# Second layer of a two-layer kernel: new queue orders on all engines, K/V bias through a picked-row product, residual through the MLP weights

## The chip, the cores and the metric

The kernel runs on one core of one Trainium2 chip. The metric is the device time in microseconds (us) of one execution; lower is better. The first layer is left as it is; the whole change lies in the second.

## What is computed

Layer 0 is group norm, attention over 32x32 positions and a projection on 16 images of 256 channels. Layer 1, the one that is changed, computes on its result, cut to what matters:

```python
pos = depthwise_conv3x3(x, conv_w)
x = x + pos + conv_b                       # x1; channels last from here
xw = windows of 15x15 (padded to 45x45)    # attention inside each window
qkv = xw @ wqkv.T + bqkv                   # 8 heads of 32
q, k = softplus(l2_normalize(q)), softplus(l2_normalize(k))
kv = einsum('bhnd,bhne->bhde', k, v) * SCALE
ksum = sum(k) + EPS
out = einsum(q, kv) / einsum(q, ksum)
x = out + x                                # x2
x = x + ((x @ wfc1.T + bfc1) @ wfc2.T + bfc2)
```

## The kernel before, in words

Everything is f32. A product that must be exact is made of three fast ones (fp32r): each operand is split into an upper part (`_u`, a cast) and a lower part (`_l`, the difference), and upper*upper, upper*lower, lower*upper are summed. fc1 and fc2 are folded at the start into one 256x256 matrix (`m_u`, `m_l`) and one bias (`mlp_bias`).

Layer 1 runs a software pipeline over the 16 images. In the code of image b the engines make q, k, v and the window states of image b, finish image b-1 (divide, add, MLP, output) and prepare x1 of image b+1 (convolution, reordering into windows, split). The order of each engine's work in one image is written out by hand; each engine walks its own list and waits on semaphores.

- TensorE (PE) walks `PRODUCTS1`. Each entry fills one of three PSUM slots (`SLOTS1 = 3`), in turn, and waits until the entry three places before has been emptied. `kv` u (`kv_products`) gives K and V of two token tiles in 12 products of 512 columns (the last, u = 4, has one tile and 6); `q` t gives one half of the channels in 12; `norm` the sums of squares of q; `den` and `num` (`attend`) the denominators and numerators of image b-1; `state` (`state`) the window states of image b; `mlp` (`mlp`) 12 products each for image b-1. `kv` and `q` wait for x1_l of the image, `mlp` for both halves of x2_l, `state` for softplus(k).
- ScalarE (ACT): `pad` and `begin_conv` start the convolution, `q_parts` empties a q slot, `k_square`, `k_rnorm`, `k_softplus` are its steps in the chain of K, `q_ln_norm`, `q_rnorm`, `q_softplus` those of q, `reciprocal` is 1/den as exp(-ln), `upper_x2` casts x2, `upper_x1` puts x1 of image b+1 into window order in five copies and casts it, `reorder` puts the result into image order in five copies. `upper_x1` writes the window buffer from which `add_attention` reads x1 of image b-1, so it waits (`x2_ready`) until both `add_attention` of the image are done.
- VectorE (DVE): `add_bias` empties the kv slots and adds the bias, `convolve` does the eight taps of one channel half as eight dependent instructions, `k_norms` and `k_normalise` are its steps in the chain of K, `weighted` is num/den, `split_v` and `tables` serve the states, `finish` adds MLP product, bias and x2.
- GpSimd (POOL): ten operations of 128x1024 for each image: `clamp_q`, `normalise_q`, `add_attention`, `lower_x2`, `lower_x1`, two of each.
- SyncE issues the load of an image (`load`) and the store of a result (`store`).

The chain of K in an image: the last kv product, `add_bias`, `k_square` (ACT), `k_norms` (DVE), `k_rnorm` (ACT), `k_normalise` (DVE), `k_softplus` (ACT), `state` (PE).

Of the kernel before, what the change touches and what calls it, by code (L numbers as in the profile page):

```python
# [898 lines left out]
def orders(image, windows):  # L899

    image = image.rearrange("p (r c) -> p r c", c=SIDE)
    for band in range(2):
# [16 lines left out]
PRODUCTS1 = [("kv", 0), ("kv", 1), ("q", 0), ("kv", 2), ("kv", 3), ("q", 1), ("kv", 4), ("norm", 0),  # L919
             ("den", 0), ("norm", 1), ("den", 1), ("num", 0), ("num", 1), ("state", 0), ("state", 1),  # L920
# [8 lines left out]
def layer1(nc, y, vectors, taps, wqkvT, kv_bias, fc1, fc2T, out):  # L929
# [11 lines left out]
    LIFT = 2.0 ** 20  # L941
    PAD = P - 1
# [6 lines left out]
    with ExitStack() as ctx:  # L949
# [14 lines left out]
        kvb = sb("kvb", [P, 2 * C])  # L964
        head_ones = sb("head_ones", [P, P])
        head_scale = sb("head_scale", [P, P])
# [45 lines left out]
        waited = sem("l1_waited")  # L1012
        tapped = [sem("l1_tapped0"), sem("l1_tapped1")]

        def for_images(eng, image):

            image(0, 0, Slots(slots, products1(True), 0), first=True)
            image(1, 1, Slots(slots, products1(False), U0))
            with eng.Fori(1, B // 2 - 1) as i:
                for p in range(2):  # L1020
                    image(i * 2 + p, p, Slots(slots, products1(False), U0 + U + p * U - 2 * U, i, 2 * U))
            before = U0 + U + (B // 2 - 2) * 2 * U
            image(B - 2, 0, Slots(slots, products1(False), before))
            image(B - 1, 1, Slots(slots, products1(False), before + U), last=True)
# [9 lines left out]
        def _(sp):  # L1034
# [24 lines left out]
            def image(b, p, sl, first=False, last=False):  # L1059
# [10 lines left out]
        def _(pe):  # L1070
            def product(o, left, right):
                terms = [(l, r) for (lu, ll), (ru, rl) in zip(left, right) for l, r in ((lu, ru), (lu, rl), (ll, ru))]
                for n, (l, r) in enumerate(terms):
                    mm = nc.tensor.matmul(o, l, r, start=(n == 0), stop=(n == len(terms) - 1))  # L1074
                return mm
# [28 lines left out]
            def kv_products(sl, b, u):  # L1104

                pe.wait_ge(x1_l_ready, CT * (b + 1))
                to = sl["kv", u]
                if needed(to.emptied):
                    pe.wait_ge(to.free, to.emptied)
                o = to.tile  # L1110
                for i, (_, first_, tokens) in enumerate(TILES[2 * u:2 * u + 2]):
                    n = slice(first_, first_ + tokens)
                    mm = product(o[0:tokens, i * HALF:(i + 1) * HALF],
                                 [(x1_u[:, k, n], x1_l[:, k, n]) for k in range(CT)],
                                 [(w_u[:, k, C:], w_l[:, k, C:]) for k in range(CT)])
                mm.then_inc(to.full, 1)
# [58 lines left out]
            def image(b, p, sl, first=False, last=False):  # L1175
# [22 lines left out]
        def _(act):  # L1198
# [28 lines left out]

# [37 lines left out]
            def k_square(sl, b):  # L1265
                act.wait_ge(k_added, NT * (b + 1))
                if needed(9 * b):
                    act.wait_ge(kv_ready, 9 * b)
# [14 lines left out]
            def reciprocal(sl, images, t):  # L1283
# [3 lines left out]
                if needed(ORDERS * CT * (images - 1)):  # L1287
                    act.wait_ge(out_ready, ORDERS * CT * (images - 1))
# [9 lines left out]
            def reorder(sl, images, m):  # L1298
# [16 lines left out]
            for t in range(CT):  # L1315
                upper_x1(0, 0, None, t)
            act.wait_ge(consts, 1)

            def image(b, p, sl, first=False, last=False):
                if not last:  # L1320
                    pad(b + 1, 0)
                    pad(b + 1, 1)
                    begin_conv(b + 1, 0)
                q_parts(sl, b, 0)
                q_parts(sl, b, 1)
                k_square(sl, b)
                if not last:
                    begin_conv(b + 1, 1)
                q_ln_norm(sl, b, 0)
                if not first:  # L1330
                    reciprocal(sl, b, 0)
                q_ln_norm(sl, b, 1)
                k_rnorm(b)
                q_rnorm(b, 0)
                if not first:
                    reciprocal(sl, b, 1)
                k_softplus(b)
                if not first:
                    upper_x2(b, 0)
                    upper_x2(b, 1)  # L1340
                q_softplus(sl, b, 0, first)
                q_rnorm(b, 1)
                if not last:
                    upper_x1(b + 1, 1 - p, sl, 0)
                    upper_x1(b + 1, 1 - p, sl, 1)
                q_softplus(sl, b, 1, first)
                if not first:
                    reorder(sl, b, 0)
# [10 lines left out]
        def _(dve):  # L1359
# [18 lines left out]
            def add_bias(sl, b, u):  # L1378
# [5 lines left out]
                for i, (n, (_, _, tokens)) in enumerate(tiles):  # L1384
                    at_ = i * HALF
                    nc.vector.tensor_tensor(k_in[0:tokens, n, :], src[0:tokens, at_:at_ + C], kvb[0:tokens, 0:C],
                                            ALU.add).then_inc(k_added, 1)
                    nc.vector.tensor_tensor(
                        v1[0:tokens, n, :, 0:P], src[0:tokens, at_ + C:at_ + 2 * C].rearrange("p (t d) -> p t d", t=CT),
                        kvb[0:tokens, C:].rearrange("p (t d) -> p t d", t=CT), ALU.add).then_inc(  # L1390
# [69 lines left out]
            def finish(sl, images, m):  # L1460

                it = sl["mlp", m]
                dve.wait_ge(it.full, it.filled)
                src = it.tile
                nc.vector.scalar_tensor_tensor(out=x2[:, m, :], in0=src[:], scalar=mlp_bias[:, m:m + 1], in1=x2[:, m, :],  # L1465
                                               op0=ALU.add, op1=ALU.add).then_inc(it.free, 1)

# [4 lines left out]
            dve.wait_ge(w_in, 6 * DMA)  # L1472
            nc.vector.tensor_copy(w_u[:], w_f).then_inc(w_split, 1)
            dve.wait_ge(w_split, 1)
            nc.vector.tensor_tensor(w_l[:], w_f, w_u[:].bitcast(F32), ALU.subtract).then_inc(w_split, 1)
            convolve(0, 1, range(8))
            dve.wait_ge(mlp_made, 1)
            for m in range(CT):
# [6 lines left out]
            dve.wait_ge(w_split, 7)  # L1485
            dve.sem_inc(w_ready, 1)

            def image(b, p, sl, first=False, last=False):
                add_bias(sl, b, 0)
                if not last:  # L1490
                    convolve(b + 1, 0, (0, 1))
                add_bias(sl, b, 1)
                if not last:
                    convolve(b + 1, 0, (2, 3))
                add_bias(sl, b, 2)
                if not last:
                    convolve(b + 1, 0, (4, 5))
                add_bias(sl, b, 3)
                add_bias(sl, b, 4)
                if not last:  # L1500
                    convolve(b + 1, 0, (6, 7))
                k_norms(b)
                split_v(sl, b)
                if not last:
                    convolve(b + 1, 1, (0, 1))
                k_normalise(b)
                if not first:
                    weighted(sl, b, 0)
                    weighted(sl, b, 1)
                if not last:  # L1510
                    convolve(b + 1, 1, range(2, 8))
                tables(sl, b, 0)
                tables(sl, b, 1)
                if not first:
                    finish(sl, b, 0)
                    finish(sl, b, 1)
# [4 lines left out]
            for m in range(CT):  # L1521
                finish(tail_slots, B, m)

        @block.gpsimd
        def _(pool):
# [26 lines left out]
            for tile, value in ((head_ones, 1.0), (head_scale, SCALE)):  # L1552
# [5 lines left out]
                                              pattern=[[HD, P // HD], [0, HD]], channel_multiplier=-1))  # L1558
            const(nc.gpsimd.memset(unlift[:], 0.5 * math.log(LIFT)))
            const(nc.gpsimd.memset(tiny[:], 1e-30))  # L1560
            pool.sem_inc(consts, 1)
# [32 lines left out]
            def image(b, p, sl, first=False, last=False):  # L1594
# [60 lines left out]
```

## Time and profile before

| | us |
|---|---|
| median of 3 runs | 3013.3 (3012.98 to 3013.32) |
| the profiled execution, its time | 3013.95 |
| its span | 3012.2 |
| layer 1 in it: first kv product to the end | 2121.5 to 3012.2 |
| busy PE, ACT, DVE, POOL over the span | 2654.4, 1937.8, 1916.4, 1856.7 |

The span is that of the profile; all durations of the rows below come from this one execution. Of layer 1 the first image, fourteen like ones and the last can be told apart; image 9 (b = 9), whose first kv product starts at 2604.34, stands for the like ones. A duration is that of one instruction; on ACT and DVE the next one starts some 0.1 us before the last has ended, so chains are better read from start to start.

### The profile page before, as it was taken

The numbers are of one execution on the slowest core, as the hardware profiler recorded it, in microseconds if no ns is written. First come the engines' busy times: TensorE is split into PE (matmuls) and PEld (weight loads), VectorE is DVE, ScalarE is ACT, GpSimd is POOL, SyncE is SP. The second block draws the span as 40 slices with busy tenths as digits, with TensorE's granted clock in tenths as the row PEclk, the third lists the DMA queues.
The fourth block names the chain that finished last, engine by engine and source line by source line (L and its number), as shares of the span: only waits on it lengthen the run. The fifth ranks groups of instructions, "written<-read, shape, count | busy, mean of one in ns | idle before, by whom it ended". The sixth has DMA issues, their size and how long they took to land. (4 is left out here: it accounts for less than half of the span.)

```text
span 3012.2 us, 36894 instructions
## 1 busy us (share of the span) xinstructions
PE 2654.4 (88%) x12136; PEld 2111.9 (70%) x12136; DVE 1916.4 (64%) x2013; ACT 1937.8 (64%) x2104; POOL 1856.7 (62%) x810
## 2 busy tenths in 40 slices
PE   4999999999999999999999999995698988989897
PEld 3777777777777777777777777774476777777676
DVE  3655646556465564655646556453788898888983
ACT  3666666666666666666666666663467677676764
POOL 2677677776777767777677776775235344453444
PEclk8999999999999999999999999997798989989899
DMA  3124222242222422224222242222010111101100
GB/s 98 43 65 111 70 63 70 64 110 70 63 70 65 109 70 63 70 60 114 70 63 70 61 112 70 49 70 83 15 43 29 42 42 42 42 28 42 42 29 29
DMA packets 56128, 189.35 MB, mean 63 GB/s; under 512 B 8083, under 2 KB 10390, under 8 KB 56086
## 3 DMA queue, kind: packets, MB, share of 16 engines
q1 hardware_dynamic: 56086, 188.80, 23.2%
q8 instruction: 25, 0.41, 0.1%
q14 instruction: 17, 0.14, 0.0%
HBM read 54.55 MB, written 33.55 MB: 29 GB/s over the span
## 5 line engine op out<-in xcount | busy, mean ns | idle before, releaser
L812 POOL TENSOR_TENSOR p_l<-p_f,p_u 128x1024 fp32r<-128x1024 f32 x512 | 1222.2, 2399 | 571.0 <-ACT p_u L531 568.8
L526 ACT ACTIVATE p_f<-slot 128x1024 f32<-128x1024 f32 x512 | 524.6, 1025 | 474.7 <-PE slot L379 471.4
L646 DVE TENSOR_REDUCE neg_max<-slot 128x1 f32<-128x1024 f32 x512 | 598.1, 1214 | 133.6 <-PE slot L352 132.9
L531 ACT CAST p_u<-p_f 128x1024 fp32r<-128x1024 f32 x512 | 537.6, 1050 | 16.2
L352 PE MATMUL slot<-key,qry 128*128 128x512 f32 x1024 | 315.7, 411 | 84.2 <-DVE yt L679 27.0
L398 PE MATMUL av<-p_l,v_on 128*128 128x512 f32 x1024 | 332.2, 406 | 43.4 <-POOL p_l L812 42.5
L377 PE MATMUL slot<-qry,key 128*128 128x512 f32 x1024 | 328.3, 402 | 14.8 <-DVEq L717 11.0
L393 PE MATMUL av<-p_u,v_on 128*128 128x512 f32 x1024 | 332.7, 406 | 5.2 <-DVE o_n L664 5.2
L1567 POOL TENSOR_SCALAR q_w<-q_w 128x1024 f32<-128x1024 f32 x32 | 88.4, 2765 | 403.0 <-ACT q_w L1247 403.0
L395 PE MATMUL av<-p_u,v_lo 128*128 128x512 f32 x1024 | 327.5, 401 | 0.0
L379 PE MATMUL slot<-qry,key 128*128 128x512 f32 x1024 | 321.9, 395 | 0.0
L352 PEld LDWEIGHTS slot<-key,qry 128*128 128x128 f32 x1024 | 183.4, 190 | 176.3 <-ACT p_f L526 39.0
L1373 DVE SCALAR_TENSOR_TENSOR conv<-y_pad,tap,conv 128x1024 f32<-128x1024 f32 x224 | 288.1, 1286 | 16.0 <-ACT conv L1212 11.2
L398 PEld LDWEIGHTS av<-p_l,v_on 128*128 128x128 f32 x1024 | 190.8, 191 | 110.1 <-POOL p_l L812 67.6
L377 PEld LDWEIGHTS slot<-qry,key 128*128 128x128 f32 x1024 | 191.8, 191 | 62.5 <-DVEq L717 11.6
L395 PEld LDWEIGHTS av<-p_u,v_lo 128*128 128x128 f32 x1024 | 195.7, 191 | 46.3
L379 PEld LDWEIGHTS slot<-qry,key 128*128 128x128 f32 x1024 | 194.7, 190 | 46.7
L393 PEld LDWEIGHTS av<-p_u,v_on 128*128 128x128 f32 x1024 | 183.6, 190 | 54.5 <-issue 10.1
L1144 PE MATMUL slot<-v,k_w 128*128 128x130 f32 x512 | 92.3, 347 | 117.5 <-ACT k_w L1281 117.5
L504 ACT ACTIVATE qk_u<-slot,vecs 128x1024 fp32r<-128x1024 f32 x64 | 71.4, 1116 | 170.2 <-PE slot L304 170.2
L664 DVE COPY o_n<-av 64x1024 f32<-64x1024 f32 x64 | 77.9, 1217 | 158.4 <-PE av L398 158.0
L1144 PEld LDWEIGHTS slot<-v,k_w 128*128 128x128 f32 x512 | 86.8, 257 | 120.9 <-ACT k_w L1281 119.6
(172 smaller groups left out, 5018.6 us busy)
## 6 DMA issues: line engine op xcount, KB each, us to landing
qry<-qk_u SPq DMA_DIRECT2D x128, 256.0 KB, 4.8
key<-qk_u SPq DMA_DIRECT2D x128, 256.0 KB, 4.7
xt<-in_x SPq DMA_DIRECT2D x16, 1024.0 KB, 7.0
yt<-in_x SPq DMA_DIRECT2D x16, 1024.0 KB, 4.9
key<-qk_l SPq DMA_DIRECT2D x64, 256.0 KB, 5.0
qry<-qk_l SPq DMA_DIRECT2D x64, 256.0 KB, 4.5
layer_out<-yt SPq DMA_DIRECT2D x16, 1024.0 KB, 4.8
y_in<-layer_out SPq DMA_DIRECT2D x16, 1024.0 KB, 4.9
```

The source lines that it names most:

```text
L352: mm = nc.tensor.matmul(out[:, n], qry1[:, h % HEADS0, i * P:(i + 1) * P], key1[:, h % HEADS0, n], start=True, stop=True)
L377: nc.tensor.matmul(out[:, n], key1[:, h, jj], qry1[:, h, n], start=True, stop=False)
L379: mm = nc.tensor.matmul(out[:, n], key2[:, s, jj], qry2[:, s, n], start=False, stop=True)
L393: nc.tensor.matmul(av[:, n], upper, p_u[:, r, n], start=(j == 0), stop=False)
L395: nc.tensor.matmul(av[:, n], lower, p_u[:, r, n], start=False, stop=False)
L398: mm = nc.tensor.matmul(av[:, n], upper, p_l[:, r, n], start=False, stop=(j == JT - 1))
L526: nc.scalar.activation(p_f[:, g % WHOLE_RING, :], src[:], ACT.Exp, scale=SCALE).then_inc(it.free, 1)
L531: nc.scalar.copy(p_u[:, g % RING, :], p_f[:, g % WHOLE_RING, :]).then_inc(p_u_ready, 1)
L646: nc.vector.tensor_reduce(neg_max[:, i:i + 1], src[:], AX.X, ALU.max, negate=True).then_inc(it.free, 1)
L812: nc.gpsimd.tensor_tensor(p_l[:, g % RING, :], p_f[:, g % WHOLE_RING, :], p_u[:, g % RING, :].bitcast(F32), ALU.subtract).then_inc(p_l_rea ...
L1144: mm = nc.tensor.matmul(o[:, at_:at_ + P + 2], k_w[:, n, t * P:(t + 1) * P], v, start=(i == 0), stop=(i == len(mine) - 1))
L1373: nc.vector.scalar_tensor_tensor(out=image_view(to), in0=y_pad[:, t, dy:dy + SIDE, dx:dx + SIDE], scalar=tap[:, t, 3 * dy + dx:3 * dy + dx ...
```

## The change

1. The bias of K and V is added in PE: before the 6 products of a token tile one more product of 512 columns (`row_pick`, two rows of ones, times `kvb_rows`, the bias in an upper and a lower part) begins the sum. What empties the slot is then a plain copy (`copy_kv`), for u = 0, 2, 4 on DVE and for u = 1, 3 on ACT.
2. The identity is added to the folded MLP matrix, so that the MLP product holds the residual. `finish` on DVE is gone; `reorder` on ACT reads the PSUM slot and adds the bias in its five instructions, which were copies from SBUF.
3. The order of all lists is new: PE makes all kv, then q, den, norm; ACT takes the K steps early and moves `pad` and `begin_conv` to the image before; DVE has the first two taps of the image after next ahead of `tables` 2; POOL has `add_attention` 0 and `lower_x2` 0 ahead of the second `clamp_q`.
4. Waits and set-up follow from that.

```diff
-PRODUCTS1 = [("kv", 0), ("kv", 1), ("q", 0), ("kv", 2), ("kv", 3), ("q", 1), ("kv", 4), ("norm", 0),
-             ("den", 0), ("norm", 1), ("den", 1), ("num", 0), ("num", 1), ("state", 0), ("state", 1),
+PRODUCTS1 = [("kv", 0), ("kv", 1), ("kv", 2), ("kv", 3), ("kv", 4), ("q", 0), ("q", 1), ("den", 0), ("den", 1),
+             ("norm", 0), ("num", 0), ("norm", 1), ("num", 1), ("state", 0), ("state", 1),
              ("mlp", 0), ("mlp", 1), ("state", 2)]
...
+                    nc.tensor.matmul(o[0:tokens, i * HALF:(i + 1) * HALF], row_pick[:, 0:tokens], kvb_rows[:],
+                                     start=True, stop=False)
                     mm = product(o[0:tokens, i * HALF:(i + 1) * HALF],
                                  [(x1_u[:, k, n], x1_l[:, k, n]) for k in range(CT)],
-                                 [(w_u[:, k, C:], w_l[:, k, C:]) for k in range(CT)])
+                                 [(w_u[:, k, C:], w_l[:, k, C:]) for k in range(CT)], begun=True)
...
# upper_x1 (ACT)
-                    it = sl["kv", (NT - 1) // 2]
-                    act.wait_ge(it.free, it.filled)
+                    it = sl["q", 1]
+                    act.wait_ge(it.full, it.filled)
...
+            def copy_kv(sl, b, u):
+                it = sl["kv", u]
+                act.wait_ge(it.full, it.filled)
+                src = it.tile
+                if needed(b):
+                    act.wait_ge(kv_ready, 9 * b)
+                    act.wait_ge(k_rn, 6 * b)
+                for i, (n, (_, _, tokens)) in enumerate(list(enumerate(TILES))[2 * u:2 * u + 2]):
+                    at_ = i * HALF
+                    nc.scalar.copy(k_in[0:tokens, n, :], src[0:tokens, at_:at_ + C]).then_inc(k_added, 1)
+                    nc.scalar.copy(
+                        v1[0:tokens, n, :, 0:P],
+                        src[0:tokens, at_ + C:at_ + 2 * C].rearrange("p (t d) -> p t d", t=CT)).then_inc(
+                            it.free if i else v_added, 1)
...
# reorder (ACT)
-                act.wait_ge(it.free, it.filled)
-                for image_, windows in orders(res[:, m, :], x2[:, m, :]):
-                    nc.scalar.copy(image_, windows).then_inc(out_ready, 1)
+                act.wait_ge(it.full, it.filled)
+                for image_, windows in orders(res[:, m, :], it.tile[:]):
+                    nc.scalar.activation(image_, windows, ACT.Identity, bias=mlp_bias[:, m:m + 1]).then_inc(out_ready, 1)
+                act.wait_ge(out_ready, ORDERS * (CT * (images - 1) + m + 1))
+                act.sem_inc(it.free, 1)
...
# ACT, one image, after
+                copy_kv(sl, b, 1)
+                copy_kv(sl, b, 3)
+                k_square(sl, b)
                 q_parts(sl, b, 0)
+                k_rnorm(b)
                 q_parts(sl, b, 1)
+                if not first:
+                    reciprocal(sl, b, 0)
+                    reciprocal(sl, b, 1)
+                q_ln_norm(sl, b, 0)
                 if not last:
                     begin_conv(b + 1, 1)
+                k_softplus(b)
                 q_ln_norm(sl, b, 1)
                 if not first:
                     upper_x2(b, 0)
+                q_rnorm(b, 0)
+                if not last:
+                    upper_x1(b + 1, 1 - p, sl, 0)
+                if not first:
                     upper_x2(b, 1)
                 q_rnorm(b, 1)
                 if not last:
                     upper_x1(b + 1, 1 - p, sl, 1)
+                if not last and not nearly:
+                    pad(b + 2, 0)
+                    pad(b + 2, 1)
+                    begin_conv(b + 2, 0)
+                q_softplus(sl, b, 0, first)
+                if not first:
+                    reorder(sl, b, 0)
                 q_softplus(sl, b, 1, first)
                 if not first:
                     reorder(sl, b, 1)
...
# DVE, one image, after
+                copy_kv(sl, 0)
                 if not last:
                     convolve(b + 1, 0, (2, 3))
+                copy_kv(sl, 2)
                 if not last:
+                    convolve(b + 1, 0, (4,))
+                copy_kv(sl, 4)
+                if not last:
+                    convolve(b + 1, 0, (5,))
+                k_norms(b)
                 if not last:
                     convolve(b + 1, 0, (6, 7))
                 k_normalise(b)
                 if not first:
                     weighted(sl, b, 0)
+                split_v(sl, b)
+                if not first:
                     weighted(sl, b, 1)
                 if not last:
+                    convolve(b + 1, 1, range(8))
                 tables(sl, b, 0)
                 tables(sl, b, 1)
-                if not first:
-                    finish(sl, b, 0)
-                    finish(sl, b, 1)
+                if not last and not nearly:
+                    convolve(b + 2, 0, (0, 1))
                 tables(sl, b, 2)
...
# POOL, one image
                 clamp_q(b, 0)
+                if not first:
+                    add_attention(sl, 1 - p, 0)
+                    lower_x2(b, 0)
                 clamp_q(b, 1)
+                if not first:
+                    add_attention(sl, 1 - p, 1)
                 normalise_q(b, 0)
                 if not first:
-                    add_attention(sl, 1 - p, 0)
-                    add_attention(sl, 1 - p, 1)
-                    lower_x2(b, 0)
                     lower_x2(b, 1)
+                if not last:
+                    lower_x1(b + 1, 1 - p, 0)
                 normalise_q(b, 1)
                 if not last:
-                    lower_x1(b + 1, 1 - p, 0)
                     lower_x1(b + 1, 1 - p, 1)
...
# set-up on DVE, ahead of convolve(0, 1, ...) and of the split of the MLP matrix
+            nc.vector.tensor_copy(kvb_u[:], kvb[:]).then_inc(bias_split, 1)
+            nc.vector.tensor_copy(kvb_rows[0:HALF_ROWS, :], kvb[0:HALF_ROWS, :]).then_inc(bias_split, 1)
...
+            nc.vector.tensor_tensor(kvb_rows[HALF_ROWS:P, :], kvb[HALF_ROWS:P, :], kvb_u[HALF_ROWS:P, :].bitcast(F32),
+                                    ALU.subtract).then_inc(bias_split, 1)
...
+                nc.vector.tensor_tensor(early[m][:, m * P:(m + 1) * P], early[m][:, m * P:(m + 1) * P], ident[:],
+                                        ALU.add).then_inc(mlp_made, 1)
```

## Rows read from the trace of the kernel before

**Rows 1.** Stretches: length, busy (count) of PE, PEld, DVE, ACT, POOL; PE clock, DMA

```profile
2604.34:2658.09 53.75, 46.74 (x246) 39.50 (x244) 47.70 (x56) 37.42 (x52) 24.31 (x10) 0.90 0.11 39
...
2173.80:2926.67 752.87, 652.34 (x3389) 549.29 (x3390) 666.19 (x768) 518.85 (x680) 340.23 (x140) 0.92 0.10 36
```

**Rows 2.** Waits from 2250 on: us in total, times, the longest

```profile
PE slot L1144 <- ACT k_w L1281: 93.2, 14, 7.0
```

**Rows 3.** Timeline of PE in image 9: start, duration, operation

```profile
2618.38 0.39 PE L1074 MATMUL slot<-x_u,w_u 128*128 128x512 f32 x1
...
2622.56 1.88 PE L1126 MATMUL slot<-q_w,head_ones 128*128 128x512 f32 x4
2624.28 2.82 PE L1159 MATMUL slot<-q_s,ks 128*128 128x225 f32 x20
2626.96 1.96 PE L1126 MATMUL slot<-q_w,head_ones 128*128 128x512 f32 x4
...
2644.10 3.83 PE L1144 MATMUL slot<-v,k_w 128*128 128x130 f32 x16 [7.00 <-ACT k_w L1281]
...
2650.93 0.48 PE L1074 MATMUL slot<-x_u,m_u 128*128 128x512 f32 x1
...
2656.61 0.61 PE L1144 MATMUL slot<-v,k_w 128*128 128x130 f32 x4
```

**Rows 4.** Timeline of ACT in image 9 and into the next

```profile
2628.60 1.02 ACT L1289 ACTIVATE x<-slot 128x1024 f32<-128x1024 f32 x1 [0.19 <-ACT q_w L1247]
...
2630.62 1.09 ACT L1247 ACTIVATE q_w<-slot,tiny 128x1024 f32<-128x1024 f32 x1
...
2639.77 2.12 ACT L1279 ACTIVATE k_w<-k_w 128x2304 f32<-128x2304 f32 x1 [4.18 <-DVEq L1427]
...
2643.96 1.03 ACT L1296 CAST x_u<-x 128x1024 fp32r<-128x1024 f32 x1
...
2649.97 1.45 ACT L1221 COPY x1wa<-x 128x450 f32<-128x450 f32 x5
...
2654.86 1.05 ACT L1258 ACTIVATE q_w<-q_w 128x1024 f32<-128x1024 f32 x1
...
2656.99 2.74 ACT L1305 COPY res<-x 128x450 f32<-128x450 f32 x10
2659.63 2.00 ACT L1204 COPY y_pad<-y_in 128x1024 f32<-128x1024 f32 x2
2661.66 1.21 ACT L1212 ACTIVATE conv<-y_in,vecs,centre 128x1024 f32<-128x1024 f32 x1
...
2666.82 1.12 ACT L1235 ACTIVATE q_f<-slot,vecs 128x1024 f32<-128x1024 f32 x1 [3.95 <-PE slot L1074]
```

**Rows 5.** Timeline of POOL in image 9

```profile
2628.60 2.77 POOL L1567 TENSOR_SCALAR q_w<-q_w 128x1024 f32<-128x1024 f32 x1 [24.45 <-ACT q_w L1247]
...
2641.22 4.68 POOL L1579 TENSOR_TENSOR x<-x1wa,x 128x1024 f32<-128x1024 f32 x2 [4.22 <-DVE x L1458]
```

**Rows 6.** Timeline of DVE in image 9 (two rows) and in the last image

```profile
2634.75 2.33 DVE L1421 TENSOR_TENSOR knw<-knw,krn 128x72 f32<-128x72 f32 x1
2637.12 2.56 DVE L1424 TENSOR_TENSOR k_w<-k_in,knw 128x2304 f32<-128x2304 f32 x1
...
2954.18 0.23 DVE L1421 TENSOR_TENSOR knw<-knw,krn 128x72 f32<-128x72 f32 x1
```

**Rows 7.** Timeline of PE after idle stretches: first image, and the tail

```profile
2121.53 0.74 PE L1074 MATMUL slot<-w_u,x_u 128*113 128x512 f32 x1 [9.26 <-POOL x_l L1583]
...
2127.19 0.40 PE L1074 MATMUL slot<-w_l,x_u 128*113 128x512 f32 x1
...
2974.72 1.28 PE L1144 MATMUL slot<-v_cut,k_w 128*128 128x130 f32 x10
...
2997.61 0.80 PE L1074 MATMUL slot<-x_u,m_u 128*128 128x512 f32 x1 [8.41 <-POOL x_l L1588]
...
3001.11 0.40 PE L1074 MATMUL slot<-x_u,m_l 128*128 128x512 f32 x1
```

More of the change, by code:

```diff
@@ L1057, in _, with image @@
             load(1)
-            def image(b, p, sl, first=False, last=False):
+            def image(b, p, sl, first=False, last=False, nearly=False):
                 if not isinstance(b, int) or b + 2 < B:
@@ L1070, in _, with product @@
         def _(pe):
-            def product(o, left, right):
+            def product(o, left, right, begun=False):
                 terms = [(l, r) for (lu, ll), (ru, rl) in zip(left, right) for l, r in ((lu, ru), (lu, rl), (ll, ru))]
                 for n, (l, r) in enumerate(terms):
-                    mm = nc.tensor.matmul(o, l, r, start=(n == 0), stop=(n == len(terms) - 1))
+                    mm = nc.tensor.matmul(o, l, r, start=(n == 0 and not begun), stop=(n == len(terms) - 1))
                 return mm
@@ L1173, in mlp, with image @@
                 mm.then_inc(to.full, 1)
-            def image(b, p, sl, first=False, last=False):
+            def image(b, p, sl, first=False, last=False, nearly=False):
                 for what, i in products1(first):
@@ L1316, in _, with image @@
                 upper_x1(0, 0, None, t)
+            for t in range(CT):
+                pad(1, t)
+            begin_conv(1, 0)
             act.wait_ge(consts, 1)
[L1319 to L1323, printed above, removed]
+            def image(b, p, sl, first=False, last=False, nearly=False):
+                copy_kv(sl, b, 1)
+                copy_kv(sl, b, 3)
+                k_square(sl, b)
                 q_parts(sl, b, 0)
+                k_rnorm(b)
                 q_parts(sl, b, 1)
-                k_square(sl, b)
+                if not first:
+                    reciprocal(sl, b, 0)
+                    reciprocal(sl, b, 1)
+                q_ln_norm(sl, b, 0)
                 if not last:
                     begin_conv(b + 1, 1)
-                q_ln_norm(sl, b, 0)
-                if not first:
-                    reciprocal(sl, b, 0)
+                k_softplus(b)
                 q_ln_norm(sl, b, 1)
[L1333 to L1337, printed above, removed]
                 if not first:
                     upper_x2(b, 0)
+                q_rnorm(b, 0)
+                if not last:
+                    upper_x1(b + 1, 1 - p, sl, 0)
+                if not first:
                     upper_x2(b, 1)
-                q_softplus(sl, b, 0, first)
                 q_rnorm(b, 1)
                 if not last:
-                    upper_x1(b + 1, 1 - p, sl, 0)
                     upper_x1(b + 1, 1 - p, sl, 1)
+                if not last and not nearly:
[5 more added lines that the diff above has]
+                    reorder(sl, b, 0)
                 q_softplus(sl, b, 1, first)
                 if not first:
-                    reorder(sl, b, 0)
                     reorder(sl, b, 1)
@@ L1477, in _ @@
             dve.wait_ge(mlp_made, 1)
+            dve.wait_ge(consts, 1)
+            for m in range(CT):
+                nc.vector.tensor_tensor(early[m][:, m * P:(m + 1) * P], early[m][:, m * P:(m + 1) * P], ident[:],
+                                        ALU.add).then_inc(mlp_made, 1)
+            dve.wait_ge(mlp_made, 3)
             for m in range(CT):
@@ L1485, in _, with image @@
             dve.wait_ge(w_split, 7)
+            dve.wait_ge(bias_split, 3)
             dve.sem_inc(w_ready, 1)
[L1488 to L1492, printed above, removed]
+            convolve(1, 0, (0, 1))
+            def image(b, p, sl, first=False, last=False, nearly=False):
+                copy_kv(sl, 0)
                 if not last:
                     convolve(b + 1, 0, (2, 3))
-                add_bias(sl, b, 2)
+                copy_kv(sl, 2)
                 if not last:
-                    convolve(b + 1, 0, (4, 5))
-                add_bias(sl, b, 3)
-                add_bias(sl, b, 4)
+                    convolve(b + 1, 0, (4,))
[3 more added lines that the diff above has]
+                k_norms(b)
                 if not last:
                     convolve(b + 1, 0, (6, 7))
[L1502 to L1505, printed above, removed]
                 k_normalise(b)
```

46 lines of the change are left out of this document (24 added, 22 removed).

## The prediction

> **What bounds the kernel now.** I read the stretches by engine first. Image 9 takes 53.75 us and images 1 to 14 take 752.87, that is 53.78 each [rows 1]. No engine fills it: DVE 47.7, PE 46.7, ACT 37.4, POOL 24.3. The bound is a circle of waits. The list of waits names the largest one of PE: the states wait for softplus(k), 14 times, 7.0 us at the longest [rows 2]. In the timeline PE stands until 2644.10, goes on at half clock, and begins the MLP at 2650.93 [rows 3]. So the chain of K, 39.8 us long from the image's start at 2604.34, looks like the bound. Beside it lies a second circle, on POOL. It starts 24.3 us into the image with the first clamp (2628.60), has ten operations of 24.3 us together and 4.2 us of wait for `weighted` [rows 1, 5]. From 2641.22 two adds and two `lower_x2`, 2.34 each, end at 2650.6, and the MLP begins at 2650.93: it had only just been released. Then come `normalise_q` 1 and two `lower_x1` of 2.4 each, to 2657.8, and the next image's first product stands at 2658.09. Both circles close at the same place. Taking 7 us out of one of them gives nothing by itself; what counts is what the new order does to POOL.
>
> **The new image, worked out.** Times in us after the image's first kv product.
>
> PE. 18 products from 2618.38 to 2622.56 give 0.232 each; `norm` is 1.72, `den` 2.68 [rows 3]. All kv with their nine new products are 63, 14.6; q is 24, 5.6; two `den` 5.4; `norm` 0 1.7. So `norm` 0 ends at 27.3, seen elsewhere at 27.5. Before, it ended at 20.0 (2624.28). The nine new products themselves are 2.1 of that; no row shows one, and I take them as the fp32r products of the same 512 columns they join. At the rate of `norm`, 1.72 for four passes of 512, they would be 1.8 dearer; at nothing, 2.1 cheaper.
>
> Chain of K. kv 4 ends at 14.6 and is copied by 15.2. `k_square` 2.1 to 17.4; DVE's reduce and max, 2.6 and 0.2, to 20.1; `k_rnorm` behind `q_parts` 0, to 20.8; taps 6 and 7 to 22.7; then `k_normalise`. Its small operation took 2.33 beside a POOL operation and 0.23 without one [rows 6]; POOL is idle here, so it is 3.8 in all (2.56 of it the product), to 26.5. K would be ready 9 us sooner than now (35.4).
>
> ACT, which is now in the way. The eight copies of u = 1 and u = 3 lie in its idle time before `k_square`. Between 1024 columns (1.00 for a pad) and 2304 (2.12) a column costs 0.9 ns, so 256 are some 0.35, 1.4 for four; at twice that K is 1.4 later, and it has 3.8 to spare before ACT takes it at 30.3 (below), so they cost nothing. `q_parts` 1 ends at 22.9. Two reciprocals at 2.02 (2628.60 to 2630.62), the second held by `den` 1 until 25.8, end at 27.9; `q_ln_norm` 0 with its hand-over 1.3, to 29.15; `begin_conv` 1.15, to 30.3; `k_softplus` 4.2 (2639.77 to 2643.96), to 34.5; `q_ln_norm` 1 to 35.8; `upper_x2` 0 to 36.85 [rows 4]. PE ends `num` 1 at 34.5, so the states start at once: the 7.0 us wait is gone, and the states, at full clock, end at 38.7.
>
> POOL. Clamp 0 29.15 to 31.9; add 0 to 34.25; now `lower_x2` 0 stands in the queue and waits for ACT's cast until 36.85 (2.6 idle), to 39.2; clamp 1 to 41.95; add 1 to 44.3; `normalise_q` 0 to 46.7 [rows 5]. Behind add 1 waits `upper_x1` 0 on ACT, since it overwrites what the add reads: 44.3 to 46.75 (2.44, half of 2649.97 to 2654.86 [rows 4]). Behind that stands `upper_x2` 1, to 47.8. Only then `lower_x2` 1, 47.85 to 50.2. `lower_x1` 0, `normalise_q` 1, `lower_x1` 1 follow, to 57.4.
>
> PE again. The MLP needs both `lower_x2`: it starts at 50.3, not at 46.6 as now. PE stands from 38.7 to 50.3, 11.6 us, in place of the 7.0. Two MLP products 5.7, `state` 2 1.5: 57.5. To this the clock is added. After 9.26 us of idle time 13 products of 512 columns took 5.66 (2.6 more than at 0.232), after 8.41 nine took 3.50 (1.4 more) [rows 7]. I take 2.0, between them: 59.5. Nothing excludes a smaller loss; nil is the lower bound here, and then ACT decides (next).
>
> ACT's end. From 47.8: `q_rnorm` 1 to 48.85, `upper_x1` 1 to 51.3 (DVE's eight taps, 35.9 to 46.4, are not late), two pads 2.0 and `begin_conv` 1.2 to 54.5, `q_softplus` 0 2.1 to 56.7, `reorder` 0. That one was 1.3 (half of 2.64). It now reads PSUM with a bias, as the activation of 1.12 does where a copy from SBUF takes 1.0 [rows 4]: 0.07 to 0.12 for each of five, and 0.2 until its own end is seen, so 1.9: 58.6. It empties the slot that the next kv 0 needs. So the next image starts at the last of 57.4 (POOL), 58.7 (ACT), 57.5 to 60.1 (PE by its clock). I take 59.4, 5.6 more than 53.78; bounds 58.7 and 60.1. After that nothing on ACT or DVE holds kv 1 or kv 2: `reorder` 1 ends 3.1 into the next image and kv 1 starts at 3.2.
>
> The Trainium skill (ScalarE: Activation LUTs, "What ACT_TABLE_LOAD costs") says that each pointer operand of an ACTIVATE adds about 93 ns. By that figure the five instructions cost 0.47 more and ACT's bound would be 58.7 or 58.8, the same sum as by the rows.
>
> Freed work. `finish` (2 x 1.28) and two of five `add_bias` leave DVE, about 5.2 us; DVE waits in the circle, so this is worth nothing but in the tail. Dependent small operations of DVE no longer beside POOL gain 2.1 and more; K has slack, so nothing either. The loads and stores of SyncE keep their places: the load is issued after `begin_conv` 1 at 30, is needed at 51, and the transfer ended within 5 us.
>
> **The sum.** Images 1 to 14: 14 x 5.6 = +78.7 (69 to 88). First image: from 2121.53 to 2173.80, 52.3, now. It has no x2 chain; clamp 1 waits for `q_ln_norm` 1 behind `k_softplus`, at 34.5, and it and four operations of 2.4 end at 46.9, so -5.3, but PE then starts image 1 at half clock, +2.0: -3.3 (0 to -5). Set-up: two copies and a subtraction of 512 columns on DVE ahead of channel half 1 of the first convolution, about 0.5 each: +1.5 (0 to 2); the adding of the identity and POOL's new constants lie beside the wait for that x1. Last image: without `begin_conv` and `upper_x1`, `lower_x2` 1 ends at 47.95 and the image at 57.2, against 49.2 now (2926.67 to just under 2976 [rows 1, 7]): +8.0 (6 to 9). Tail: `finish` of 1.3 goes, `reorder` is 0.3 longer: -1.0. Together +83.9. The profiled execution then has a span of 3012.2 + 83.9 = 3096.1 and, with the 1.75 between its span and its time, 3097.9. That execution lies 0.65 over the median of 3013.3, so I forecast **3097** us, 84 or 2.8% slower. By the bounds of the terms it is 3084 to 3110.
>
> **Rivals.**
>
> *The circle opens* (faster). The mechanism: POOL's operations are slowed now by DVE and run shorter when beside taps alone. PE would then be the bound: 46.7 busy of which 2.5 is lost clock, plus 2.1 and the gaps, 48.8 for an image, -70 us, about 2943. It decides from the point where the 21.05 us from clamp 0 to the end of `lower_x2` 1 shrink to 15.5 with the cold start, or 17.5 without. Against it: the ten operations take 24.31 in the steady image [rows 1], and an add pair of 4.68 ran beside taps already [rows 5]. The Trainium skill (SBUF — State Buffer, "Who interferes with whom") says that a DVE instruction with at most one SBUF input outside the two-port modes does not contend with GpSimd; the taps are such instructions, and by this rule POOL gains nothing. Chance 7%, with all times between 2943 and 3007.
>
> *Nothing moves.* The K chain saves what POOL's late start costs, if ACT's queue lets `upper_x2` pass sooner than I have it: 3013. 5%.
>
> *POOL alone, milder.* The late `norm` 0 moves clamp 0 from 24.3 to 29.15, 4.85, while POOL's idle time falls from 4.7 to 2.6 and 1.2. If the cast of x2 and `reorder` 0 come sooner by the hand-overs and the clock loss is nil, an image takes 55.0 to 57.4: +17 to +51 from fourteen images and about 1 from the rest, 3031 to 3065. 15%.
>
> *Also kv waits.* If the five instructions of `reorder` from PSUM take 0.3 each longer, `reorder` 0 ends at 60 and `reorder` 1 at 5 into the next image, which holds kv 1: 62 for an image, 14 x 8.2 + 10 = +125, 3138. For it: no row shows ACT reading PSUM in window order. Against: the 0.1 above. 8%.
>
> *My forecast*, 3084 to 3110: 65%.
>
> **Range and chances.** To hold 8 in 10 the range takes the forecast, the milder case and the near part of the last: 3035 to 3115. A difference of 0.2%, 6 us, is about what a measurement of this kernel can tell from none. Faster by more 7%, within 5%, slower 88%.
>
> **What the new profile would show.** Period 59.4 between the first kv products. No wait of `state` for softplus(k), but one of some 11.6 us of the MLP's first product for `lower_x2`, with the clock at half in its first 3 to 5 us. Clamp 0 of POOL 29 us into the image, a wait of 2.6 ahead of `lower_x2` 0 and of 1.2 ahead of `lower_x2` 1, both for ACT. `upper_x1` 0 waiting for add 1 on POOL, 5 to 7 us. PE 49 of 59 busy. I am wrong if POOL's ten operations sum to under 20, or if clamp 0 starts before 26.

## The result and the profile after

| | before | after |
|---|---|---|
| median, us | 3013.31 (4 executions, 3012.98 to 3013.97) | 3101.8 (4 executions, 3099.29 to 3105.69) |
| profiled execution: time, span | 3013.95, 3012.2 | 3099.29, 3097.6 |

The ratio is 1.0295 [1.0277, 1.0312]: 88 us slower, where 84 was forecast. Both profiled executions are used for what follows; their spans differ by 85.4.

First the stretches of the kernel after, two like images one behind the other. Columns are those of [rows 1].

```profile
2645.85:2705.90 60.05, 48.84 (x252) 40.37 (x251) 39.30 (x45) 41.06 (x59) 25.17 (x10) 0.89 0.09 35
2586.60:2645.85 59.25, 47.97 (x253) 39.80 (x253) 39.30 (x45) 39.36 (x57) 25.18 (x10) 0.91 0.10 35
2166.64:3004.11 837.47, 680.30 (x3514) 563.37 (x3515) 550.08 (x630) 564.55 (x796) 352.62 (x140) 0.90 0.09 33
```

DVE is 8 us less busy in an image than in [rows 1], PE 1 to 2 us more, POOL 0.9 more, and an image takes 6 us more. Nothing became full; the waits moved. The list of waits (us in total, times, the longest) says where to:

```profile
PE slot L1077 <- POOL x_l L1624: 163.8, 15, 11.3
...
ACT x1wb L1226 <- POOL x L1615: 45.6, 7, 6.5
POOL x_l L1624 <- ACT x_u L1320: 40.3, 27, 1.7
ACT x1wa L1226 <- POOL x L1615: 39.1, 6, 6.5
```

The 93.2 us in which the states waited for softplus(k) [rows 2] are gone. In their place the first MLP product waits fifteen times for `lower_x2` on POOL, 163.8 us. ACT waits for POOL (`upper_x1` for the second add), and POOL for ACT (`lower_x2` for the cast). The timeline of PE over image 8 answers to [rows 3]. Its first kv product stands at 2586.57 (the stretch above was cut at 2586.60):

```profile
2612.31 1.96 PE L1131 MATMUL slot<-q_w,head_ones 128*128 128x512 f32 x4
...
2621.32 2.05 PE L1149 MATMUL slot<-v,k_w 128*128 128x130 f32 x16
...
2624.33 1.50 PE L1149 MATMUL slot<-v,k_w 128*128 128x130 f32 x12
...
2637.11 0.79 PE L1077 MATMUL slot<-x_u,m_u 128*128 128x512 f32 x1 [11.28 <-POOL x_l L1624]
2637.70 0.63 PE L1077 MATMUL slot<-x_l,m_u 128*128 128x512 f32 x1
...
2644.37 0.61 PE L1149 MATMUL slot<-v,k_w 128*128 128x130 f32 x4
...
2645.85 0.47 PE L1116 MATMUL slot<-kvb_rows,row_pick 128*113 128x512 f32 x1
```

The states start at 34.7 us into the image without a wait and at full clock (16 products in 2.05, where it was 3.83). Then PE stands for 11.3 us, and the first MLP products last 0.63 instead of 0.40: they run at the half clock. POOL in the same image, against [rows 5]:

```profile
2615.80 2.76 POOL L1603 TENSOR_SCALAR q_w<-q_w 128x1024 f32<-128x1024 f32 x1 [32.07 <-ACT q_w L1268]
2618.53 3.31 POOL L1615 TENSOR_TENSOR x<-x1wb,x 128x1024 f32<-128x1024 f32 x1
2623.57 2.36 POOL L1624 TENSOR_TENSOR x_l<-x,x_u 128x1024 fp32r<-128x1024 f32 x1 [1.74 <-ACT x_u L1320]
...
2628.63 2.34 POOL L1615 TENSOR_TENSOR x<-x1wb,x 128x1024 f32<-128x1024 f32 x1
...
2634.62 2.36 POOL L1624 TENSOR_TENSOR x_l<-x,x_u 128x1024 fp32r<-128x1024 f32 x1 [1.33 <-ACT x_u L1320]
```

and ACT, against [rows 4]:

```profile
2617.01 2.11 ACT L1303 ACTIVATE k_w<-k_w 128x2304 f32<-128x2304 f32 x1
...
2622.45 1.04 ACT L1320 CAST x_u<-x 128x1024 fp32r<-128x1024 f32 x1 [0.18 <-ACT q_w L1268]
...
2631.07 1.45 ACT L1226 COPY x1wb<-x 128x450 f32<-128x450 f32 x5 [6.51 <-POOL x L1615]
...
2633.50 1.04 ACT L1320 CAST x_u<-x 128x1024 fp32r<-128x1024 f32 x1
...
2643.17 1.71 ACT L1329 ACTIVATE res<-slot,mlp_bias 128x450 f32<-128x450 f32 x5
```

The two belong together. POOL's add 1 ends at 2630.97; only then may ACT run `upper_x1` 0 (2631.07), and the cast of x2 half 1 stands behind it (2633.50), though what it reads was ready at the same 2630.97. POOL waits for that cast (2634.62), and PE for POOL (2637.11).

The 85.4 us by stretch, each cut at the first kv product of an image in both traces; the last image ends with its last `state`. In the kernel before, the first kv product of the last image stands at 2926.43, and [rows 1] cuts 0.24 us later, so its 752.87 is 752.6 here and its 53.78 for an image is 53.76:

| stretch | before | after | difference | forecast |
|---|---|---|---|---|
| up to layer 1 | | | -2.6 | none |
| its set-up | 38.19 | 39.65 | +1.5 | +1.5 |
| first image | 52.3 | 46.27 | -6.0 | -5.3 |
| fourteen images | 752.6 | 837.47 | +84.8 | +78.7, and +2.0 for the cold start |
| last image | 49.6 | 57.9 | +8.4 | +8.0 |
| tail | 36.2 | 35.6 | -0.6 | -1.0 |

The cold start (PE begins that image at half clock, after a wait of 4.39) is visible as one image of 61.49 us, the first of the fourteen; the other thirteen take 59.69 each, in turn 59.27 and 60.20.

### The profile page after: what moved, and what is told of

Same layout as the page of the kernel before. It is cut to its first block and busy times, and to the rows that moved or that the text cites. A ratio compares the mean times of both kernels' runs of the same rounds, so it can differ in the third digit from the quotient of the medians.

```text
span 3097.6 us, 37272 instructions
## 1 busy us (share of the span) xinstructions
PE 2686.5 (87%) x12280; PEld 2131.2 (69%) x12280; DVE 1787.5 (58%) x1858; ACT 1987.2 (64%) x2232; POOL 1871.4 (60%) x815
## 5 line engine op out<-in xcount | busy, mean ns | idle before, releaser
L1077 PE MATMUL slot<-x_u,m_u 128*128 128x512 f32 x128 | 67.6, 528 | 175.0 <-POOL x_l L1624 175.0
L1077 PEld LDWEIGHTS slot<-x_u,m_u 128*128 128x128 f32 x128 | 32.5, 254 | 185.5 <-issue 137.2
```

What stands on the lines that cost most here:

```text
L1077: mm = nc.tensor.matmul(o, l, r, start=(n == 0 and not begun), stop=(n == len(terms) - 1))
```

## The experiments

All were run beside the kernel before, whose medians then were 3013.9 and 3014.3. "Period" is the mean length of the fourteen like images in the profile, from first kv product to first kv product; 53.76 before, 59.82 after.

| kernel | median, us | ratio to before | period |
|---|---|---|---|
| `e2_cast_first` | 3091.08 | 1.0257 [1.0240, 1.0275] | 59.25 |
| `e3_filler` | 3092.23 | 1.0266 [1.0249, 1.0283] | 59.21 |
| `e23_both` | 3089.87 | 1.0261 [1.0241, 1.0280] | 59.18 |
| `e4_reorder_ahead` | 3061.59 | 1.0154 [1.0139, 1.0169] | 56.60 |
| `e5_arithmetic_only` | 3057.61 | 1.0143 [1.0126, 1.0160] | 56.64 |
| `e1_norm_early` | 3175.29 | 1.0532 [1.0516, 1.0547] | 65.33 |
| `v1_new_order` | 3003.15 | 0.9960 [0.9948, 0.9973] | 52.63 |
| `v2_lower_on_dve` | 3011.83 | 0.9989 [0.9981, 0.9998] | 53.38 |

**The cast ahead of the copy (`e2_cast_first`).** The kernel after, with the cast of x2 half 1 ahead of `upper_x1` 0 on ACT:

```diff
+                if not first:
+                    upper_x2(b, 1)
                 if not last:
                     upper_x1(b + 1, 1 - p, sl, 0)
-                if not first:
-                    upper_x2(b, 1)
```

> The changed kernel, with upper_x2 1 taken by ScalarE ahead of upper_x1 0. In the changed kernel's trace GpSimd waits 1.3 us ahead of lower_x2 1, because the cast stands behind upper_x1 0. My theory (the circle over GpSimd and the MLP bounds): lower_x2 1 ends 1.2 us sooner, an image takes 58.6 instead of 59.8, together -16 us: 3086. Rival (this wait is hidden, ScalarE's last reorder opens the next image anyway): 3102, no change.

```profile
2632.13 0.79 PE L1077 MATMUL slot<-x_u,m_u 128*128 128x512 f32 x1 [9.93 <-POOL x_l L1624]
```

The MLP's wait on PE is 9.93 us, not 11.28: the 1.3 us came out of the circle on POOL, as they should. But the time fell by 10.7 us, not by 1.3 for each of fifteen images. Something else ended the image after some 0.6 of it, and 3091 is 5 us over the 3086 expected.

**No half clock (`e3_filler`).** The kernel after, with 44 products of constants into the MLP's empty slot while PE waits; the sum that follows starts the slot anew, so the output is unchanged.

```diff
-            def mlp(sl, images, m):
-                pe.wait_ge(x2_l_ready, CT * images)
+            def mlp(sl, images, m, fill=0):
...
+                for _ in range(fill):
+                    nc.tensor.matmul(o[:, 0:HALF], m_u[:, 0, 0:P], w_u[:, 0, 0:HALF], start=True, stop=True)
+                pe.wait_ge(x2_l_ready, CT * images)
```

> The changed kernel, with 44 more products of 512 columns in each image, on constants, into the MLP's own slot while TensorE waits for lower_x2 1 (the MLP's first product overwrites them). They take 10.2 of the 11.2 us of idle time, so TensorE's clock should stay up. My theory: the 2.0 to 2.7 us that the half clock costs the MLP go, an image is then bound by ScalarE's reorder 0 at 58.4 or by TensorE at 57.5, so 58.4 instead of 59.8, -20 us and 2.5 for the last image: 3080. Rival (the clock's loss is hidden behind ScalarE's end of the image): 3102. Rival (the filler is in the way): later than 3102.

```profile
2621.88 10.28 PE L1174 MATMUL slot<-w_u,m_u 128*128 128x512 f32 x44
2633.47 0.50 PE L1077 MATMUL slot<-x_u,m_u 128*128 128x512 f32 x1 [1.30 <-POOL x_l L1626]
2633.80 0.40 PE L1077 MATMUL slot<-x_l,m_u 128*128 128x512 f32 x1
...
2641.36 0.49 PE L1116 MATMUL slot<-kvb_rows,row_pick 128*113 128x512 f32 x1 [0.47 <-ACTq L1333]
...
2645.41 0.46 PE L1116 MATMUL slot<-kvb_rows,row_pick 128*113 128x512 f32 x1 [0.55 <-ACTq L1333]
```

Here the 24 products take 5.7 us, so in the kernel after, where they took 7.26 (2637.11 to 2644.37) and 8.26 in the image behind it, the half clock cost 1.6 and 2.6 us in turn. Taking this away gave only 9.6 us, and the rows say why: kv 0 now waits for the end of `reorder` 0 on ACT, and kv 1 for `reorder` 1. kv 1 starts 4.05 us into the image, where my working had 3.2. That lateness goes round: the work of the image starts later with it (POOL's first clamp stands 30.0 us into the image, not 29.2), so ACT's own circle is 59.2 long and not the 58.7 that I had. Hence 3092 and not the 3080 expected.

**Both (`e23_both`).** The two edits together.

> Both edits: the cast first and the filler. By my theory ScalarE's reorder 0, 58.4 after the image's start, is then the bound, and the second edit adds almost nothing to the filler alone: 3079. Rival (TensorE and GpSimd alone make the circle, ScalarE's end doesn't bind): the two gains add, 56.4 for an image, 3052 to 3062.

```profile
PE slot L1116 <- ACTq L1333: 27.4, 24, 1.8
...
2641.62 0.48 PE L1116 MATMUL slot<-kvb_rows,row_pick 128*113 128x512 f32 x1 [1.74 <-ACTq L1333]
```

The gains do not add. PE and POOL finish earlier and the 1.74 us ahead of kv 0 take it all back; the period is 59.18, as with either edit. So in the kernel after there are two circles of nearly equal length: POOL's (with the half clock), 59.3 to 60.2, which holds it, and ACT's, 59.2, which takes over when the first is shortened. The expectation had this order of things, with 58.4 for ACT's circle; the 0.8 us that are missing there, times fourteen, are its 11 us.

**The slot freed first (`e4_reorder_ahead`).** `e23_both`, with both `reorder` ahead of both `q_softplus` on ACT:

```diff
-                q_softplus(sl, b, 0, first)
                 if not first:
                     reorder(sl, b, 0)
-                q_softplus(sl, b, 1, first)
-                if not first:
                     reorder(sl, b, 1)
+                q_softplus(sl, b, 0, first)
+                q_softplus(sl, b, 1, first)
```

> The run with the cast first and the filler, and ScalarE now takes both reorders ahead of both q_softplus. In that run the next image's first product waited 1.7 us for reorder 0, with TensorE long done, so ScalarE's end of the image bound it at 59.1. My theory: with reorder 0 about 2 us sooner TensorE and GpSimd bind, 56.6 for an image, 2.5 x 14 less than 3090: 3053 to 3060. Rival (another engine, VectorE with its tables or the late q_softplus in the next image, takes the place at once): 3085 to 3095.

```profile
2679.27 0.48 PE L1116 MATMUL slot<-kvb_rows,row_pick 128*113 128x512 f32 x1
```

kv 0 follows `state` 2 with no wait, and the image takes 56.35 (from 2622.92). The parts now add: the MLP starts 50.5 into the image in the kernel after; less 1.3, and 5.7 for its products and 1.5 for `state` 2, gives 56.4. This shows both circles: with ACT's opened, what was taken out of POOL's and out of the clock arrives in the time (3061.6, 1.6 over the upper end of what was expected). The order of ACT alone, without the two other edits, was not run; in the kernel after nothing on PE waits for `reorder` 0, so little is to be expected of it.

**The new arithmetic in the old orders (`e5_arithmetic_only`).** The kernel before with parts 1 and 2 of the change (the products with the bias, the identity, `reorder` from PSUM) and nothing of part 3; all copies out of the kv slots are on DVE, where `add_bias` was, and each engine's order is that of before.

```diff
             def image(...):   # DVE
-                add_bias(sl, b, 0)
+                copy_kv(sl, 0)
...
-                if not first:
-                    finish(sl, b, 0)
-                    finish(sl, b, 1)
```

> The new arithmetic (picked-row product, plain copies on VectorE, identity in the MLP matrix, reorder from PSUM with the bias) in all the orders of the kernel before. My theory: the products before norm 0 are later by 7 of the 9 new ones or more, 1.6 to 2.1 us, and both circles of the kernel before with them, so an image takes 55.4 to 56: 3039 to 3048, and the new orders cost the other 55 us. Rival (the wait of 7 us hides the new products): 3013. Rival (the 2.6 us less of VectorE shorten the circle): 2975 to 3000.

```profile
2669.47 3.77 PE L1149 MATMUL slot<-v,k_w 128*128 128x130 f32 x16 [6.97 <-ACT k_w L1302]
...
2684.17 0.48 PE L1116 MATMUL slot<-kvb_rows,row_pick 128*113 128x512 f32 x1 [0.68 <-ACTq L1328]
```

The wait for softplus(k) is as before, 6.97. An image grew by 2.9: the nine products would be 2.1 of it by the rate of the others, and kv 0 waits 0.5 to 0.7 for `reorder` 0, which now holds the slot until it is done. By the medians the arithmetic alone is 43 of the 88 us, and the orders, with the copies of u = 1 and u = 3 on ACT, add the other 44. That is more than the 3039 to 3048 expected of it. The profiled execution took 3066.10, 8.5 over the median of the four; its tail was 45.9 us long at a mean granted clock of 0.60, where the kernel after has 35.6 and 0.81. So only its images are read here, and they are 40 us of the 43. How much of that is owed to the products alone was not run.

**The norms earlier (`e1_norm_early`).** The kernel after, with `norm` 0 and 1 ahead of `den` 0 and 1 on PE and `q_ln_norm` 0 ahead of the reciprocals on ACT.

```diff
-PRODUCTS1 = [..., ("q", 1), ("den", 0), ("den", 1), ("norm", 0), ("num", 0), ("norm", 1), ("num", 1), ...
+PRODUCTS1 = [..., ("q", 1), ("norm", 0), ("den", 0), ("norm", 1), ("den", 1), ("num", 0), ("num", 1), ...
```

> The changed kernel with both norm products ahead of the den products on TensorE, and ScalarE's q_ln_norm 0 ahead of the reciprocals; nothing else. Rival (the late norm product alone is what costs, since it starts GpSimd 5 us late): clamp 0 starts 5 us sooner and an image is 3 to 5 us shorter, 3027 to 3060. My theory: GpSimd's queue still stands behind lower_x2 0, which waits for k_softplus on ScalarE, and num 1 now waits for q_ln_norm 1 behind the same k_softplus; add 1 ends at 46.4 instead of 44.3, an image takes 61.5, 3120 to 3135. The order of ScalarE and GpSimd is as much of the cause as the place of norm.

```profile
2630.90 0.48 PE L1116 MATMUL slot<-kvb_rows,row_pick 128*113 128x512 f32 x1 [2.83 <-ACTq L1331]
...
2669.55 4.84 PE L1164 MATMUL slot<-q_s,kv 128*128 128x225 f32 x20 [5.79 <-ACTq L1270]
```

The direction was as my theory had it, the size was not: 3175 against 3120 to 3135. POOL's first clamp starts 25.2 us into the image, 4 sooner, and yet the image is 5.5 longer. `num` 1 takes the slot that `norm` 1 filled, and it is emptied by `q_ln_norm` 1, which stands on ACT behind `k_softplus`: 5.8 us of wait on PE, then add 1, `upper_x1` and `reorder` all late, 2.8 ahead of the next kv 0. I had moved an entry of PE's list past the point at which ACT frees its slot. An order that starts POOL early has to be mended on ACT too.

**A whole order (`v1_new_order`).** That is what this one does. `norm` 0, `den` 0, `norm` 1, `den` 1 on PE; on ACT both `q_ln_norm` and a `q_rnorm` around the reciprocals and ahead of `k_softplus`, both casts of x2 ahead of `upper_x1`, both `reorder` ahead of the pads and `q_softplus`; on DVE four taps of channel half 1 ahead of `weighted` 0, and `tables` 2 ahead of the next taps; on POOL the order of before. No filler.

```diff
                 q_ln_norm(sl, b, 0)
                 if not last:
                     begin_conv(b + 1, 1)
-                k_softplus(b)
+                if not first:
+                    reciprocal(sl, b, 0)
                 q_ln_norm(sl, b, 1)
+                q_rnorm(b, 0)
+                if not first:
+                    reciprocal(sl, b, 1)
+                k_softplus(b)
...
# POOL
                 clamp_q(b, 0)
-                if not first:
-                    add_attention(sl, 1 - p, 0)
-                    lower_x2(b, 0)
                 clamp_q(b, 1)
```

> A new order on the arithmetic of the changed kernel: norm ahead of den; ScalarE takes q_ln_norm 1, q_rnorm 0 and both reciprocals ahead of k_softplus, both casts of x2 ahead of upper_x1, the reorders ahead of pad and q_softplus; VectorE does four taps of channel half 1 while it waits for num 0, and tables 2 ahead of the taps of the image after next; GpSimd has its order of the kernel before. By the same way of working out: clamp 0 at 24 to 25, adds end at 38.9, lower_x2 1 at 43.6, TensorE at 51.8 with 1 us of clock, GpSimd at 50.8; 51.8 for an image against 53.8 of the kernel before, about 2985 (2970 to 3005). Rival (another order only moves the wait, as the change did): 3013 or more.

```profile
2612.41 7.35 POOL L1604 TENSOR_SCALAR q_w<-q_w 128x1024 f32<-128x1024 f32 x2 [24.66 <-ACT q_w L1268]
...
2622.06 5.95 POOL L1616 TENSOR_TENSOR x<-x1wa,x 128x1024 f32<-128x1024 f32 x2
```

```profile
2624.43 3.53 PE L1149 MATMUL slot<-v,k_w 128*128 128x130 f32 x16 [1.62 <-ACT k_w L1305]
...
2632.81 0.50 PE L1077 MATMUL slot<-x_u,m_u 128*128 128x512 f32 x1 [2.39 <-POOL x_l L1625]
...
2634.67 0.63 PE L1077 MATMUL slot<-x_l,m_u 128*128 128x512 f32 x1
...
2641.51 0.48 PE L1116 MATMUL slot<-kvb_rows,row_pick 128*113 128x512 f32 x1
```

It beats both kernels: 0.4% under the kernel before, 3.2% under the kernel after, with the same arithmetic that costs 43 us in the old orders. PE waits 1.6 for softplus(k), 2.4 for POOL, and not at all for `reorder`. It is within the 2970 to 3005 expected, and 18 us above its 2985. Some 12 us of the 18 lie in the fourteen images (52.63 on the mean, 51.8 expected). `lower_x2` 1 ends 44.7 us into the image where 43.6 was worked out, and PE waits for it: POOL's two clamps take 7.35 us and its two adds 5.95, where [rows 5] have 2.77 each and 4.68, some 3.1 us an image more, of which these 1.1 get through. The clock cost less than the 1 us allowed for it. The images are of two lengths, 51.99 when all MLP products run at the full clock and 53.54 when eight of them run at half, as in the one shown (the row at 2634.67); the MLP starts at 44.8 in both kinds, so the difference is the clock, 0.6 us on the mean. The DVE rows beside POOL's are these:

```profile
2611.85 2.56 DVE L1455 TENSOR_TENSOR k_w<-k_in,knw 128x2304 f32<-128x2304 f32 x1
...
2621.23 2.24 DVE L1429 TENSOR_TENSOR v_cut<-v,cut_mask 128x1300 f32<-128x1300 f32 x1
```

The K product, which reads two tiles in SBUF, began 0.56 ahead of the first clamp and held it up until 2614.41; `split_v` began ahead of the first add and held that one up.

**Part of POOL's chain on DVE (`v2_lower_on_dve`).** `v1_new_order` with both `lower_x2` on DVE, after tap 5 of channel half 1; DVE was 39.3 busy in an image.

```diff
# DVE
                 if not last:
-                    convolve(b + 1, 1, range(4, 8))
+                    convolve(b + 1, 1, (4, 5))
+                if not first:
+                    lower_x2(b, 0)
+                    lower_x2(b, 1)
+                if not last:
+                    convolve(b + 1, 1, (6, 7))
```

> The same, with both lower_x2 on VectorE, behind its taps 4 and 5 of channel half 1. My theory (GpSimd's ten operations are the spine of the bound; VectorE does such a one in about half the time): mlp 0 starts at 41.5, TensorE, with its tables wait, ends at 50.2, 50 for an image, 2950 to 2970. Rival (a VectorE instruction with two inputs in SBUF waits for GpSimd's running one, as the 2.33 us of a 72-column product showed, and makes up for the gain): same as the run before, 2985.

```profile
2633.51 5.37 DVE L1493 TENSOR_TENSOR x_l<-x,x_u 128x1024 fp32r<-128x1024 f32 x2
```

```profile
2634.46 3.34 POOL L1622 TENSOR_TENSOR q_w<-q_f,q_w 128x1024 f32<-128x1024 f32 x1
```

```profile
2643.50 0.47 PE L1077 MATMUL slot<-x_u,m_u 128*128 128x512 f32 x1 [1.43 <-DVEq L1482]
```

This missed: 2950 to 2970 were expected. The two subtractions take 5.4 us on DVE, no less than the 4.7 they took on POOL. Both operands lie in SBUF, and POOL's add and `normalise_q` run beside them: the second subtraction ends 1.1 us after `normalise_q` does; POOL's `normalise_q` is 1.0 longer in turn. The MLP starts only 0.3 us sooner than in `v1_new_order`. Taps 6 and 7 come behind the subtractions, and `tables` behind the taps, and `tables` empties the slot that `mlp` 1 needs: PE waits 1.43 us for it in the middle of the MLP, a wait that `v1_new_order` does not have. The kernel is 9 us slower than `v1_new_order`. The expectation that had the sharing of the two engines as its rival named the mechanism; the price was larger still.

An order with `split_v` and the K product out of the way of POOL's clamps and adds was not tried, nor the bias of K and V on DVE in the order of `v1_new_order`.

## Why the prediction was right, and where its steps were off

- **K no longer the bound: right.** K was ready 26.4 us into the image (2613.0 from 2586.57; forecast 26.5), `k_softplus` began at 30.4 (30.3), the states at 34.7 (34.5) with no wait. The eight copies on ACT cost nothing, as said.
- **POOL starts late: right.** `clamp_q` 0 at 29.2 (29.15).
- **POOL's two waits: right in place, one of them mis-sized.** Ahead of `lower_x2` 1 there were 1.33 us (1.2). Ahead of `lower_x2` 0 1.74, not 2.6: add 0 took 3.31 and not 2.35, as it began while `split_v` was running on DVE. I had not seen that; it cost nothing here, because the cast on which `lower_x2` 0 waits was later still. In `v1_new_order` the same thing was no longer covered and did cost.
- **The MLP's start: 50.5, forecast 50.3.** The casts came 0.1 later than my chain had them, and the release of PE another 0.1.
- **The half clock: right on the mean.** 1.6 and 2.6 us in turn, where I had taken 2.0. `e3_filler` gives the base.
- **The period: 59.69 in thirteen images, forecast 59.4.** The list itself came to 59.5 and I took 59.4; with the 0.2 of the MLP's start that is the +4 us by which the term of fourteen images was short.
- **ACT's end as the lower bound of 58.7: wrong by 0.5.** The step that failed is "nothing on ACT or DVE holds kv 1". Once kv 0 waits for `reorder` 0, kv 1 waits for `reorder` 1, and the circle is 59.2 long. It made no difference to the forecast, since PE came later still, but it is why the first two repairs gave half of what was expected, and it made the milder rival (55.0 to 57.4 with no clock loss) unreachable without a new order on ACT: `e23_both`, which is that case, has 59.18.
- **First image and cold start:** -6.0 and +1.8 against -5.3 and +2.0. Last image +8.4 against +8.0. Set-up +1.5 as forecast. Tail -0.6 against -1.0. The -2.6 ahead of layer 1 lie in code that the change leaves alone.
- **The rivals.** The circle did not open: POOL's ten operations took 25.2, not less than 24.3. kv waits were not there in the kernel after. Their place was right, though: `reorder` 0 was 0.8 from being the gate, and was it in `e3_filler`.
- **The bounds of the sum.** Added up as they stand, the terms give 3082 to 3111 and not 3084 to 3110; the measured 3101.8 lies within either.

## What to carry to other kernels

When the longest wait of the bounding engine is removed and another circle closes at nearly the same place, the wait comes back under another name; lay out every circle with its length before trusting the gain of one, and expect repairs to show only together. An entry moved in one engine's list takes its PSUM slot with it, so see who empties that slot and where that stands in the other engine's list. An operation that waits in an in-order queue (here `upper_x1` for add 1) should stand behind everything that is already ready and that somebody waits for.

## What the runs showed of the hardware

- **DVE and POOL often take turns when a DVE instruction has both inputs in SBUF, and the one that has begun holds the other up.** A clamp that began 0.54 us into the K product took 4.64 instead of 2.76 (in `e1_norm_early`); an add beside `split_v` 3.31 instead of 2.34; the pairs in `v1_new_order` lost 1.9 and 1.3; in the other direction `v_cut` took 2.24 instead of 1.50 behind POOL's `normalise_q`. The taps, whose second input lies in PSUM, ran at their usual 1.28 beside POOL. It is not so for every pair: in the kernel before, `v_cut` began 1.0 us into a clamp (2629.61, beside the clamp at 2628.60 of [rows 5]) and took its usual 1.50, and the clamp its usual 2.77. Which POOL instructions hold DVE up, and in which part of their run, was not tested. The Trainium skill (SBUF — State Buffer, "Who interferes with whom") says that a DVE instruction with two SBUF inputs contends with a GpSimd one that reads SBUF and that the order of issue decides who blocks; most of the tensor-tensor rows agree, with up to 1.9 us for one instruction; the `v_cut` beside the clamp does not.
- **Waiting costs PE more than the wait.** In the kernel after, after 11.2 to 11.3 us of idle time, 8 and 13 MLP products of 512 columns in turn ran 0.43 us apart instead of 0.23, which is half the clock, and 8 to 14 after 9.9 us in `e2_cast_first`. With the filler in the same wait all ran at 0.23. The length of the last wait alone does not give the number: in `v1_new_order` the waits for POOL were 2.2 to 3.9 us, with none or eight.
- **A copy out of PSUM on ACT is cheap.** 256 columns start 0.26 us apart; the five instructions of one `reorder` (two of 450 columns, two of 60, one of 4) with a bias take 1.71, against 1.44 to 1.48 for the same five as copies from SBUF in `upper_x1`.
